# Graph attention on one core: one comparison of every eighth step moved from VectorE to ScalarE

## The edit

In steps whose number leaves 7 when divided by 8, VectorE compares head 0 alone and ScalarE heads 1, 2 and 3; before, VectorE had heads 0 and 1 and ScalarE heads 2 and 3. Even steps had this share already. `act_signs` takes what `dve_signs` leaves.

```diff
         def dve_signs(t):
 
-            return [0] if t % 2 == 0 else [0, 1]
+            return [0] if t % 2 == 0 or t % 8 == 7 else [0, 1]
 
         def act_signs(t):
 
             return [h for h in range(H) if h not in dve_signs(t)]
```

## What the kernel has to compute

```python
def _L0_gnn_ref(x, adj, W, a, gamma, beta):
    h = (x @ W).reshape(n, heads, head_dim)              # n = 8192, 4 heads of 32
    src = jnp.einsum('nhd,d->nh', h, a[:head_dim, 0])
    dst = jnp.einsum('nhd,d->nh', h, a[head_dim:, 0])
    e = src[:, :, None] + dst.T[None, :, :]
    e = jnp.where(e > 0, e, ALPHA * e)                   # ALPHA = 0.2
    mask = adj[:, None, :] > 0
    e = jnp.where(mask, e, NEG_INF)
    attn = jax.nn.softmax(e, axis=-1)
    out = jnp.einsum('nhm,mhd->nhd', attn, h)
    out = out.reshape(n, heads * head_dim)
    mu = jnp.mean(out, axis=-1, keepdims=True)
    var = jnp.var(out, axis=-1, keepdims=True)
    return (out - mu) / jnp.sqrt(var + LN_EPS) * gamma + beta

h = jnp.maximum(_layernorm(x, axis=-1), 0.0)
x = x + _L0_gnn_ref(h, adj, W, a, gamma, beta)
```

## The kernel as it stood

| | |
|---|---|
| time, median of 3 runs | 1661.3 us (1659.45 to 1664.72) |
| profiled execution | 1657.08 us, its span 1655.3 us |
| TensorE busy | 1571.0 us, 95% of the span |
| VectorE busy | 1585.5 us, 96% |
| ScalarE busy | 1444.7 us, 87% |
| GpSimd busy | 85.6 us, 5% |
| mean granted TensorE clock | 0.991 of full speed |
| DMA | 369.01 MB, mean 223 GB/s |

### Profiler output for the unedited kernel

The page is one execution under the profiler, slowest core; times in us unless marked ns, Lnnn a source line. Parts: engine busy times, 40 slices in busy tenths (PEclk is TensorE's granted clock), DMA queues, the critical chain, the costliest instruction groups (busy, mean ns, idle before and its releaser), DMA issues. The chain is left out here.

```text
span 1655.3 us, 55666 instructions
## 1 busy us (share of the span) xinstructions
PE 1571.0 (95%) x25159; PEld 1493.1 (90%) x25159; DVE 1585.5 (96%) x2132; ACT 1444.7 (87%) x1476; POOL 85.6 (5%) x81
## 2 busy tenths in 40 slices
PE   5778889999999999999999999999999999999995
PEld 5778888999999999999999999999999999999995
DVE  6699999999999999999999999999999999999996
ACT  5399889988899898998999899988899988998892
POOL 4000000010000110010100110000100100001101
PEclk9989999999999999999999999999999999999998
DMA  6868798999999899998999889979999989998860
GB/s 183 216 158 208 189 246 213 222 230 225 247 253 247 205 231 272 254 210 219 265 254 236 214 243 254 254 201 246 227 257 235 251 211 264 244 231 220 211 155 15
DMA packets 371249, 369.01 MB, mean 223 GB/s; under 512 B 275904, under 2 KB 301376, under 8 KB 371008
## 3 DMA queue, kind: packets, MB, share of 16 engines
q1 hardware_dynamic: 369968, 364.89, 87.5%
q10 hardware_dynamic: 1040, 0.52, 0.1%
HBM read 293.80 MB, written 4.46 MB: 180 GB/s over the span
## 5 line engine op out<-in xcount | busy, mean ns | idle before, releaser
L1024 PE MATMUL psum<-weights,maskB 128*128 128x132 f16 (+1 forms) x16384 | 1499.5, 219 | 0.0
L1024 PEld LDWEIGHTS psum<-weights,maskB 128*128 128x128 fp8e4 x16384 | 1274.9, 96 | 67.9
L1020 PE MATMUL psum<-weights,edge_cols 128*128 128x264 f16 x4096 | 1118.5, 273 | 32.6 <-DVE maskB L765 32.3
L903 ACT ACTIVATE below<-hbig,steep 128x1024 fp8e4<-128x1024 f32 x640 | 678.2, 1140 | 69.3 <-DVE maskB L765 66.3
L1025 PE MATMUL psum<-weights,maskB 128*128 128x33 f16 x4096 | 737.8, 180 | 0.0
L903 ACT ACTIVATE below<-s_first,steep 128x1024 fp8e4<-128x1024 f32 x640 | 679.0, 1139 | 60.4 <-DVE maskB L765 57.0
L765 DVE TENSOR_TENSOR maskB<-below,edge_cols 128x2048 uint16<-128x2048 uint16 x512 | 622.8, 1216 | 30.0 <-issue 13.7
L1020 PEld LDWEIGHTS psum<-weights,edge_cols 128*128 128x128 fp8e4 x4096 | 400.5, 98 | 40.1 <-issue 20.0
L1025 PEld LDWEIGHTS psum<-weights,maskB 128*128 128x128 fp8e4 x4096 | 397.3, 97 | 0.0
L582 DVE TENSOR_SCALAR region<-region 128x2048 uint8<-128x2048 f32 x256 | 313.1, 1224 | 0.0
L751 DVE TENSOR_SCALAR below<-s_first,negd 128x1024 uint8<-128x1024 f32 x384 | 274.7, 743 | 4.8 <-DMA s_first<-sd_scratch 4.8
(11 more groups left out here) (95 smaller groups left out, 333.4 us busy)
## 6 DMA issues: line engine op xcount, KB each, us to landing
region<-in_adj_dram SPq DMA_DIRECT2D x256, 1024.0 KB, 7.6
s_first<-sd_scratch SPq DMA_DIRECT2D x16, 512.0 KB, 6.5
hbig<-sd_scratch SPq DMA_DIRECT2D x16, 512.0 KB, 6.5
edge_cols<-region SPq DMA_TRANSPOSE x256, 7.9
x_res<-in_x_dram SPq DMA_DIRECT2D x8, 512.0 KB, 7.4
out_dram<-x_res SPq DMA_DIRECT2D x16, 256.0 KB, 6.4
weights<-in_x_dram SPq DMA_DIRECT2D x7, 512.0 KB, 7.2
weights<-in_x_dram ACTq DMA_DIRECT2D x1, 512.0 KB, 4.2
```

The costliest lines, as they stand in the source:

```text
L903: last = nc.scalar.activation(below[:, t % DEEP, h], s_rows[b % 2][:, h], ACT.Sigmoid, bias=steep[:, k:k + 1, h], scale=-STEEP, saturate=F ...
L1020: nc.tensor.matmul(acc_u[it][:, ::2], edge_cols[:, group % 2, j, cols], weights_all[:, k, ::2], start=False, stop=False, skip_group_check= ...
L1024: nc.tensor.matmul(acc[it][:, h::H], mB, w[:, h:4 * H - 1:H], start=False, stop=False, skip_group_check=True)
```

## Measured

New time over old: 0.9894, so faster.

The time fell from 1662.5 us (median of 6 runs, 1659.45 to 1665.89) to 1643.3 us (6 runs, 1637.46 to 1646.84), a ratio of 0.9894 with a 95% interval of 0.9874 to 0.9913, or 19 us. The profiled spans, 1655.3 and 1635.8 us, differ by 19.5 us.

What follows compares the result with a forecast made beforehand. VectorE was taken to bound the first block, and TensorE to run level with it later, waiting 13.6 us for masks. 5 us in the first block plus those 13.6 less 2 to 3 gave 16 us, to 1645 us, range 1638 to 1655.

Steps and rivals of the forecast that it cites:

- The main cause: VectorE makes masks TensorE waits for; the change takes 64 comparisons of about 0.7 us from it, 45 us in all.
- ScalarE's room: From 300 to 1600 us ScalarE has 113.2 us of waits for masks and would take about 58 us of work there.
- The forecast's other side: ScalarE's three steps of three comparisons delay every group of eight steps by 0.9 us, giving 1703 us; slower had 0.05.
- The first block: VectorE bounds the first block outright; about seven groups of eight steps give 0.7 us each, 5 us.
- the later blocks' gain: After the first block, the gain stops at TensorE's 13.6 us of mask waits, with 2 to 3 us left.
- The sum forecast: Whole kernel: first block's 5 us plus the later blocks' gain, total 16 us, to 1645 us.
- The milder reservation: Masks that wait for the transposed edges would keep part of TensorE's 13.6 us of waits.

## Afterwards

### Why the prediction was right, and where a step missed

**The main cause held.** VectorE makes the masks that TensorE waits for, and 64 comparisons fewer on it are what took the kernel from 1662.5 to 1643.3 us. With that work left out and given to nobody, the kernel took 1646.97 us against 1660.28 before it on the same chip, a ratio of 0.9913 (0.9887 to 0.994) where the change itself has 0.9894 (0.9874 to 0.9913); with the work given to ScalarE on top of an unchanged VectorE it took 1661.26 us, a ratio of 1.000 (0.9982 to 1.0017).

**ScalarE's room held.** The forecast was that about 58 us of new work would fit into 113 us of its waits after 300 us. The waits fell by 56.8 us, to 56.4. The forecast's other side, three steps of three comparisons in a row that delay the masks by 0.9 us in each group of eight steps (1703 us), did not happen. The profile after seems to show some of it, a line of 12.0 us in which masks waited for ScalarE, but that line names the wrong engine. All six of its waits stand at the start of a group of eight steps, and ScalarE's part of that step had ended 5 to 8 us before the mask began; what ended just before the mask was the last of the group's four DMA transposes.

**The first block held.** Forecast 5 us, measured 4.3: eight steps there went from 26.77 to 26.11 us. The forecast counted 0.7 us for a comparison from the 1.41 us that two of them span; the pitch is 0.66.

**The step that missed is the size of the later blocks' gain.** The forecast took TensorE's 13.6 us of waits between 300 and 1600 us as all there was, left 2 to 3 us of them, and so counted 11 us. It was 14.2. The row of matmul idle time was too small a measure: the weight loads of the same line waited 17.7 us in the same stretch. The start times of the steps say more. From the start of one step to the start of the next TensorE takes 2.92 us where it waits for nothing. Added up over the steps after the first block where this distance was over 3.05 us, what went beyond 2.92 us was 22.1 us before and 7.9 us after, 14.2 us less; each block's second step is left out, as the extra matmuls of the first make it late in either kernel. The Trainium skill, "Perfetto Trace Analysis", section "Tensor Engine Instruction (MATMUL, LD_WEIGHTS)", says that the end of a TensorE instruction is computed by the profiler, not observed. The trace agrees in so far as two rows for one wait differ, 13.6 and 17.7 us, and both are below the 22.1 us of the starts; that the computed ends are the reason is not shown. The sum forecast was 16 us. Of the 19.5 us between the two spans 1.0 us lies ahead of the first tile, where the change touches nothing; that part is not its doing.

**The milder reservation held in part.** The forecast said that masks waiting for the transposed edges could keep part of the gain. Measured by the starts of the steps, they keep 4.8 us of TensorE's time: of the 7.9 us that are left, 4.8 stand at seven first steps of a group of eight, and each of those masks had waited for a transpose. Before, that was 3.1 us of 22.1; most of it, 15.6 us, stood inside the groups, in steps in which VectorE also finishes rows, and of that the change left 3.2 us. With the comparison taken out in the middle of each group instead of at its end, all 7.4 us that were left stood at such starts.

VectorE's waits show the same from its side. It was relieved by 64 x 0.66 = 42 us, and the run became 19 us shorter; the rest is in its waits before a mask, most of which cost TensorE nothing. After the change, line 765, which makes the masks (what its engine sat idle for, us, times; "issue" is time for which the profile names nothing):

```profile
its engine sat idle before it (us, times) until:
  issue: 16.9, 11
  ACT below L903: 15.8, 10
  PE psum L1025: 12.3, 14
  DMA edge_cols<-region: 7.5, 3
```

52.7 us in all, 30.0 before. 42.3 us of it (24.5 before) stand ahead of the first mask of a group of eight steps. Apart from the very first mask and one in the last eight steps, each of those waits ended 0.3 us after the landing of the group's fourth transpose, in both traces. One such place after the change, the DMA queue and then VectorE and TensorE's weight loads:

```profile
979.91 1.25 SPq L390 DMA_TRANSPOSE edge_cols<-region  x1
981.21 0.58 SPq L409 DMA_DIRECT2D hbig<-sd_scratch  x1
...
982.44 3.51 SPq L390 DMA_TRANSPOSE edge_cols<-region  x1
...
986.62 3.85 SPq L390 DMA_TRANSPOSE edge_cols<-region  x1
990.52 0.69 SPq L409 DMA_DIRECT2D hbig<-sd_scratch  x1
...
991.86 4.83 SPq L390 DMA_TRANSPOSE edge_cols<-region  x1
```

```profile
1002.99 1.22 DVE L765 TENSOR_TENSOR maskB<-below,edge_cols 128x2048 uint16<-128x2048 uint16 x1 [3.10 <-issue]
```

```profile
1004.26 0.10 PEld L1020 LDWEIGHTS psum<-weights,edge_cols 128*128 128x128 fp8e4 x1 [1.14 <-DVE maskB L765]
```

The first transpose is issued at 979.91, as TensorE finishes the group before last and frees its buffer; the fourth lands at 1002.71; the mask starts at 1002.99, ScalarE's part having been done at 994.1; TensorE waits 1.14 us. From buffer free to mask that is 23.1 us, and TensorE needs 23.4 for the eight steps between. So VectorE cannot build up a lead across the start of such a group, and time saved on it beyond this point turns into this wait. It is one of the longer ones: over all groups but the first two the median is 21.3 us. All seven late starts are those of the sixth to eighth group of a block, and while the transposes of these are issued, the same queue also loads the next block's rows (line 409 above); in the last block, which has no such load, masks waited at most 0.2 us at the sixth and seventh group. This is read from the traces; no run took the wait away or moved the loads. The first block is still bound by VectorE: 206.2 us, where the later ones take 188 to 190.

### What to carry to other kernels

Where two engines are nearly level, the gain from relieving one is capped by how late the other starts its steps, so measure that by the distance of step starts from the step that waits for nothing, and not by the idle time of one row. An engine with many short waits spread over all steps may take work worth half their sum for free, as ScalarE did here with 57 of 113 us. After such a move, look for the waits of the relieved engine that grew, and then for those among them that the other engine feels: here VectorE waits 42.3 us at the starts of groups, nearly all of it behind the transposes, and TensorE feels 4.8 us of that after the first block. Those show what the next change has to move.

### What was not expected

Before the first tile, the same instructions take a different time from run to run: the first tile started at 89.8 and 88.8 us in the traces before and after, but at 94.8 us in the run with VectorE's comparison left out and at 96.9 in the one with ScalarE's added, though nothing differs there. TensorE in two windows of the changed kernel (length, busy time, instructions, granted clock, DMA share, GB/s):

```profile
24.00:32.00 8.00, 7.09 (x62) 1.00 0.44 175
32.00:40.00 8.00, 7.54 (x69) 1.00 0.00 0
```

and of the run with VectorE's comparison left out:

```profile
24.00:32.00 8.00, 8.00 (x40) 1.00 0.44 176
32.00:40.00 8.00, 8.00 (x48) 1.00 0.01 3
```

40 and 48 instructions instead of 62 and 69, with no idle time and the same granted clock in the record, 1.00 of the 2.4 GHz level. Why they were slower is not shown. The first tile's start alone differs by up to 8.1 us here, so kernels that differ by less than half a per cent are better compared from the first tile on.
